# Grid graph convolution with group norm and gate: sums taken from the neighbour adds, three kinds of chunks, three slots of x

**Profiler page.** The page is one execution under the profiler, slowest core; times in us unless marked ns, Lnnn a source line. Parts: engine busy times, 40 slices in busy tenths (PEclk is TensorE's granted clock), DMA queues, the critical chain, the costliest instruction groups (busy, mean ns, idle before and its releaser), DMA issues.

```text
span 821.4 us, 8936 instructions
## 1 busy us (share of the span) xinstructions
PE 780.0 (95%) x2036; PEld 361.0 (44%) x2036; DVE 740.1 (90%) x874; ACT 696.4 (85%) x627; POOL 515.0 (63%) x768
## 2 busy tenths in 40 slices
PE   0489999999999999999999999999999999999997
PEld 0234444444444444444444444444444444444443
DVE  6889999999898889899888989888989888999997
ACT  1799998999899999899998999899999999999620
POOL 0455766576766677676667676667676667767651
PEclk9999999999999999999999999999999999999999
DMA  8969999999999999999999999999999999996547
GB/s 360 428 271 338 397 375 390 391 390 375 397 371 370 387 397 397 366 375 399 391 395 402 382 392 357 402 387 370 407 409 382 391 381 393 390 379 259 230 173 288
DMA packets 28961, 302.52 MB, mean 368 GB/s; under 512 B 3344, under 2 KB 3984, under 8 KB 4752
## 3 DMA queue, kind: packets, MB, share of 16 engines
q1 hardware_dynamic: 14688, 151.33, 49.7%
q10 hardware_dynamic: 14256, 151.00, 43.9%
HBM read 151.32 MB, written 150.99 MB: 368 GB/s over the span
## 4 chain that ended last, share of the span: by engine, by line
PE 94%; DVE 2%; DMA 2%; ACT 1%; issue 1%; SPq 0%; DVEq 0%
PE ps L563 62%; PE ps L566 29%; DMA x_ring<-in_x 2%; DVE sums L477 1%; ACT junk_xx L228 1%; PE ps_gate L539 1%; PE ps_gate L543 1%; PE ps_mean L527 1%; PE ps_gate L534 0%; PE ps_gate L547 0%; ACT junk_x L214 0%; DVE s_buf L397 0%; DVE x_ring L424 0%; DVE s_buf L401 0%; SPq L181 0%
## 5 line engine op out<-in xcount | busy, mean ns | idle before, releaser
L563 PE MATMUL ps<-s_buf,w_scaled 128*128 128x512 f32 x1152 | 562.1, 607 | 0.0
L563 PEld LDWEIGHTS ps<-s_buf,w_scaled 128*128 128x128 f32 x1152 | 204.6, 191 | 208.3 <-issue 208.0
L566 PE MATMUL ps<-x_ring,w_plus_eye 128*128 128x512 f32 x564 | 288.8, 594 | 0.0
L228 ACT ACTIVATE junk_xx<-x_ring,moments 128x3072 bf16<-128x3072 f32 x96 | 273.9, 2853 | 2.1
L214 ACT ACTIVATE junk_x<-x_ring 128x3072 bf16<-128x3072 f32 x90 | 248.7, 2763 | 21.6 <-ACT x_ring L270 20.2
L424 DVE SCALAR_TENSOR_TENSOR x_ring<-ps,bias,x_ring 128x1536 f32<-128x1536 f32 x98 | 177.7, 1813 | 4.9 <-PE ps L563 4.3
L401 DVE TENSOR_TENSOR s_buf<-x_ring 128x1536 f32<-128x1536 f32 (+1 forms) x98 | 170.4, 1738 | 0.0
L566 PEld LDWEIGHTS ps<-x_ring,w_plus_eye 128*128 128x128 f32 x564 | 107.4, 191 | 135.4 <-issue 135.4
L411 DVE TENSOR_TENSOR s_buf<-s_buf,x_ring 128x1520 f32<-128x1520 f32 (+1 forms) x98 | 166.5, 1699 | 0.1
L270 ACT ACTIVATE x_ring<-ps,bias 128x1536 f32<-128x1536 f32 x94 | 143.3, 1525 | 27.0 <-PE ps L566 26.4
L397 DVE TENSOR_TENSOR s_buf<-x_ring 128x1520 f32<-128x1520 f32 x94 | 163.8, 1743 | 0.0
(11 more groups left out here) (44 smaller groups left out, 376.2 us busy)
## 6 DMA issues: line engine op xcount, KB each, us to landing
x_ring<-in_x SPq DMA_DIRECT2D x96, 1536.0 KB, 10.0
out<-x_ring ACTq DMA_DIRECT2D x93, 1536.0 KB, 8.7
out<-x_ring ACTq DMA_DIRECT2D x6, 768.0 KB, 3.3
fc<-in_fc SPq DMA_DIRECT2D x2, 64.0 KB, 11.1
gcn_w<-in_gcn_w SPq DMA_DIRECT2D x1, 64.0 KB, 12.2
eye<-in_eye SPq DMA_DIRECT2D x1, 64.0 KB, 11.8
mean_mix<-in_mean_mix SPq DMA_DIRECT2D x1, 64.0 KB, 11.6
gcn_b<-in_gcn_b SPq DMA_DIRECT2D x1, 0.5 KB, 11.8
```

The costliest lines, as they stand in the source:

```text
L228: nc.scalar.activation(junk_xx[:, :], x_flat(u, j * TPIX, TPIX), ACT.Square, bias=column(moments, u, 1), accum_out=column(squares, u, THIR ...
L563: last = nc.tensor.matmul(bank, w_scaled[u % 2][:, :], s_buf[k % SBUFS][:, b * BANK:(b + 1) * BANK], start=True, stop=not on_act(t, k))
L566: last = nc.tensor.matmul(bank, w_plus_eye[u % 2][:, :], x_flat(u, k * CPIX + b * BANK, BANK), start=False, stop=True)
```

**Old kernel.**

| | before |
|---|---|
| time, median of 3 runs (lowest to highest) | 822.53 us (822.41 to 823.63) |
| the profiled execution's own time; its span | 823.26 us; 821.4 us |
| busy: TensorE, VectorE, ScalarE, GpSimd | 780.0 (95%), 740.1 (90%), 696.4 (85%), 515.0 us (63%) |
| granted TensorE clock, mean | 0.997 |
| DMA moved; mean rate | 302.52 MB; 368 GB/s |
| highest rate in a slice (40 slices of the span) | 428 GB/s |
| load of a third of x, issue to landing, median | 10.0 us |
| store of a third, issue to landing, median | 8.7 us |
| store of half a third (last image), median | 3.3 us |

**Computes.**

```python
# x: (32 images, 128 channels, 96, 96), fp32
def _gn(v, G=32, eps=1e-5):              # groups of 4 channels
    m = mean(v over group); s = var(v over group)
    return (v - m) / sqrt(s + eps)

def _L0_conv_ref(x, w_fc1, w_fc2, gcn_w, gcn_b):
    y = x.mean(axis=(2, 3))
    y = sigmoid(relu(y @ w_fc1.T) @ w_fc2.T)
    xg = x * y[:, :, None, None]          # gate per image and channel
    # edges of the 96 x 96 grid: from above, from the left, from itself;
    # norm = 1/sqrt(deg(src)*deg(dst)), 1/3 inside, other values along the edges
    xw = xg.reshape(b, c, n).transpose(0, 2, 1) @ gcn_w
    out = segment_sum(xw[:, src] * norm, dst) + gcn_b
    return out back in (b, c, h, w)

result = x + _L0_conv_ref(_gn(x), w_fc1, w_fc2, gcn_w, gcn_b)
```

**Modification.**

- **Sums.** VectorE's first add becomes a `scalar_tensor_tensor` whose accumulator gives the sum of what it wrote; it works on thirds (2,976 or 3,072 pixels) in place of chunks. The sum of x is put together from the three accumulators, the sum of the top and the bottom row, and a difference of two pixels. ScalarE's sum pass is gone.
- **Squares** are taken around a shift, the mean of the first third, and corrected later by the square of mean minus shift.
- **Three kinds of chunks** of 1,024 pixels, three each per image, in three PSUM buffers of two banks. MIXED: TensorE adds x by a second matmul, ScalarE evacuates. ADDED: VectorE evacuates and adds x. SEEDED: ScalarE first writes x into PSUM, the matmul accumulates onto it, ScalarE evacuates. The middle third gets one neighbour add, the outer thirds two.
- **Slots** of x fall from four to three; s is now two buffers of a whole image. The last image is stored in thirds too.
- Hidden layer, scaled weights and bias move from VectorE to ScalarE, the weights plus identity to GpSimd. The loop over images is unrolled.

```diff
-    SLOTS = 4
-    CHUNKS = 6
-    ROWS = H // CHUNKS
-    CPIX = ROWS * W
-    BANKS = CPIX // BANK
-    PE_ADDS_X = (1, 3, 5)
-    SBUFS = 6
+    SLOTS = 3
+    BANKS = 2
+    CPIX = BANK * BANKS
+    KINDS = 3
+    ORDER = (0, 1, 3, 2, 6, 4, 7, 8, 5)
+    CHUNKS = len(ORDER)
+    SEEDED, ADDED, MIXED = 0, 1, 2
...
-            def sum_third(t, u, j):
-                act.wait_ge(x_in[j], t * 16 + 16)
-                act.wait_ge(sums_done, t * THIRDS + j)
-                nc.scalar.activation(junk_x[:, :], x_flat(u, j * TPIX, TPIX), ACT.Identity,
-                                     accum_out=column(sums, u, THIRDS, j)).then_inc(sums_done, 1)
+            def take_shift(t):
+                if t < 2:
+                    act.wait_ge(shift_mixed, t + 1)
+                else:
+                    act.wait_ge(squares_mixed, t)
+                nc.scalar.activation(of(shift, t), mixes(t - 1, MIXED_SHIFT), ACT.Identity,
+                                     scale=2.0 * PIX / (2 * TPIX - 2 * W)).then_inc(shift_ready, 1)
...
+            def seed(t, q):
+                act.wait_ge(x_in[ORDER[q] // THIRDS], 16 * (t + 1))
+                if t or q:
+                    before = (t, q - KINDS) if q >= KINDS else (t - 1, q - KINDS + CHUNKS)
+                    act.wait_ge(act_took, act_takes(*before))
+                else:
+                    act.wait_ge(seeded, 1)
+                nc.scalar.activation(ps_chunk(q), x_chunk(t, q), ACT.Identity).then_inc(seeded, 1)
...
+            for t in range(-2, IMAGES):
+                now, soon, later = t >= 0, 0 <= t + 1 < IMAGES, t + 2 < IMAGES
+                if now:
+                    take(t, 0)
+                    seed(t, 3)
+                if soon:
+                    square(t + 1, 1)
+                if now:
+                    take(t, 2)
+                if soon:
+                    take_moments(t + 1)
+                    square(t + 1, 2)
+                if now:
+                    take(t, 3)
+                    seed(t, 6)
+                    store(t, 0)
+                if soon:
+                    guess_rstd(t + 1)
+                if now and later:
+                    take_shift(t + 2)
+                if now:
+                    take(t, 5)
+                if soon:
+                    take_hidden(t + 1)
+                if now:
+                    take(t, 6)
+                if soon:
+                    exp_gate(t + 1)
+                    seed(t + 1, 0)
+                    scale_weights(t + 1)
+                if later:
+                    if t < 0:
+                        take_shift(t + 2)
+                    square(t + 2, 0)
+                if soon:
+                    take_bias(t + 1)
+                if now:
+                    take(t, 8)
+                    store(t, 2)
+                    store(t, 1)
...
+            def add_up(t, j):
+                dve.wait_ge(x_in[j], 16 * (t + 1))
+                if t >= 2:
+                    dve.wait_ge(chunk_mixed, (t - 2) * CHUNKS + (4, None, 8)[j])
+                first = W if j == 0 else j * TPIX
+                n = (j + 1) * TPIX - first
+                done = first_summed if j == 0 else rest_summed
+                nc.vector.scalar_tensor_tensor(out=s_flat(t, first, n), in0=x_flat(t, first, n), scalar=1.0,
+                                               in1=x_flat(t, first - W, n), op0=ALU.mult, op1=ALU.add,
+                                               accum_out=stat(t, j)).then_inc(done, 1)
...
+            def add_up_and_left(t):
+                dve.wait_ge(x_in[0], 16 * (t + 1))
+                dve.wait_ge(x_in[1], 16 * (t + 1))
+                if t >= 2:
+                    dve.wait_ge(chunk_mixed, (t - 1) * CHUNKS)
+                nc.vector.scalar_tensor_tensor(out=s_flat(t, TPIX, TPIX), in0=x_flat(t, TPIX - W, TPIX), scalar=1.0,
+                                               in1=x_flat(t, TPIX - 1, TPIX), op0=ALU.mult, op1=ALU.add,
+                                               accum_out=stat(t, 1)).then_inc(rest_summed, 1)
...
+            add_up(0, 0)
+            for t in range(-1, IMAGES):
+                now, soon, later = t >= 0, t + 1 < IMAGES, t + 2 < IMAGES
+                if soon:
+                    add_up_and_left(t + 1)
+                    add_up(t + 1, 2)
+                    sum_end_rows(t + 1)
+                if now:
+                    take(t, 1)
...
+                if later:
+                    add_up(t + 2, 0)
+                if soon:
+                    take_dev(t + 1)
+                    take_var(t + 1)
+                take(t, 4)
+                if soon:
+                    refine_rstd(t + 1)
+                    add_left(t + 1, 0)
+                    scale_gate(t + 1)
+                take(t, 7)
+                if soon:
+                    add_left(t + 1, 2)
...
+            def mix_chunk(t, q, after):
+                k, kind = ORDER[q], q % KINDS
+                j = k // THIRDS
+                pe.wait_ge(w_ready, t + 1)
+                pe.wait_ge(s_ready[j], S_STEPS[j] * (t + 1))
+                before = (t, q - KINDS) if q >= KINDS else (t - 1, q - KINDS + CHUNKS)
+                if kind == SEEDED:
+                    pe.wait_ge(seeded, t * 3 + q // KINDS + 2)
+                elif before[0] >= 0 and kind == ADDED:
+                    pe.wait_ge(dve_took, dve_takes(*before))
+                elif before[0] >= 0:
+                    pe.wait_ge(act_took, act_takes(*before))
...
+                    last = nc.tensor.matmul(bank, w_scaled[t % 2][:, :], s_flat(t, pixel, BANK),
+                                            start=kind != SEEDED, stop=kind != MIXED, skip_group_check=kind == SEEDED)
+                    if kind == MIXED:
+                        last = nc.tensor.matmul(bank, w_plus_eye[t % 2][:, :], x_flat(t, pixel, BANK),
+                                                start=False, stop=True)
```

More of the change, by code:

```diff
@@ L37, in gated_grid_gcn, with act_takes, dve_takes @@
     TROWS = H // THIRDS
-    PE_ADDS_X = (1, 3, 5)
-    SBUFS = 6
-    LEAD = 4
+    BANK = 512
+    BANKS = 2
[4 more added lines that the diff above has]
+    SEEDED, ADDED, MIXED = 0, 1, 2
     K_EDGE = float(np.sqrt(1.5) - 1.0)
     K_CORNER = float(np.sqrt(4.5) - 1.5)
[L47 to L57, removed]
+    STATS = 8
+    def act_takes(t, q):
+        return t * 6 + sum(p % KINDS != ADDED for p in range(q + 1))
+    def dve_takes(t, q):
+        return t * 3 + sum(p % KINDS == ADDED for p in range(q + 1))
     ctx = ExitStack()
@@ L67, in gated_grid_gcn @@
         x_ring = sb("x_ring", [CH, SLOTS * PIX])
-        s_buf = [sb(f"s_buf{n}", [CH, CPIX]) for n in range(SBUFS)]
-        junk_x = sb("junk_x", [CH, TPIX], bf16)
-        junk_xx = sb("junk_xx", [CH, TPIX], bf16)
+        s_buf = [sb(f"s_buf{n}", [CH, PIX]) for n in range(2)]
+        junk = sb("junk", [CH, TPIX], bf16)
         gcn_w = sb("gcn_w", [CH, CH])
@@ L79, in gated_grid_gcn @@
         gcn_b = sb("gcn_b", [CH, 1])
[L80 to L99, removed]
+        stats = sb("stats", [CH, IMAGES * STATS])
+        means_junk = sb("means_junk", [CH, 5])
+        dev_junk = sb("dev_junk", [CH, 5])
+        squares_junk = sb("squares_junk", [CH, THIRDS])
+        moments = sb("moments", [CH, IMAGES])
+        shift = sb("shift", [CH, IMAGES])
+        offset = sb("offset", [CH, IMAGES])
+        offset_sq = sb("offset_sq", [CH, IMAGES])
+        dev = sb("dev", [CH, IMAGES])
+        minus_var = sb("minus_var", [CH, IMAGES])
+        logv = sb("logv", [CH, IMAGES])
+        guess = sb("guess", [CH, IMAGES])
+        vgg = sb("vgg", [CH, IMAGES])
+        newton = sb("newton", [CH, IMAGES])
+        rstd_3 = sb("rstd_3", [CH, IMAGES])
+        pooled = sb("pooled", [CH, IMAGES])
+        hidden = sb("hidden", [CH, IMAGES])
+        expz = sb("expz", [CH, IMAGES])
+        expz1 = sb("expz1", [CH, IMAGES])
+        gate = sb("gate", [CH, IMAGES])
+        scale = sb("scale", [CH, IMAGES])
+        bias = sb("bias", [CH, IMAGES])
         edge = [sb(f"edge{n}", [CH, H, 2]) for n in range(2)]
@@ L133, in gated_grid_gcn @@
         edge_steps = sem("edge_steps")
-        vertical_done = sem("vertical_done")
-        s_summed = sem("s_summed")
-        s_ready = sem("s_ready")
+        lefts_added = sem("lefts_added")
+        edges_up = sem("edges_up")
+        s_ready = [sem(f"s_ready{j}") for j in range(THIRDS)]
+        S_STEPS = (3, 2, 1)
+        seeded = sem("seeded")
         chunk_mixed = sem("chunk_mixed")
-        out_ready = [sem(f"out_ready{k}") for k in range(CHUNKS)]
+        act_took = sem("act_took")
@@ L159, in columns, with x_flat @@
[L159 to L174, removed]
+        def x_flat(t, pixel, n):
+            return x_ring[:, t % SLOTS * PIX + pixel:t % SLOTS * PIX + pixel + n]
@@ L176, in gated_grid_gcn, with stat, mixes @@
+        def stat(t, n, count=1):
+            return stats[:, t * STATS + n:t * STATS + n + count]
+        T0, T1, T2, ROWS, ENDS, SQUARES = range(6)
```

(160 more changed lines are left out.)

397 lines of the change are left out of this document (173 added, 224 removed).

**Effect.** The edit cost 7.1% of the run time.

| | before | after |
|---|---|---|
| time, median | 822.51 us (822.41 to 823.63) | 881.68 us (879.82 to 895.78) |
| ratio of after to before | | 1.0708, 95% interval 1.0694 to 1.0722 |
| the profiled execution's span | 821.4 us | 879.8 us |
| granted TensorE clock, mean | 0.997 | 0.946 |
| busy: TensorE, VectorE, ScalarE, GpSimd | 780.0, 740.1, 696.4, 515.0 us | 752.9, 692.0, 622.3, 476.1 us |

The change made the kernel 7% slower, although every engine works less and the transfers land sooner. One of the four executions of the changed kernel (895.78 us) ran in a slower state and is left out of the ratio.

A forecast was written before the change was run, and what follows sets the result against it. VectorE's order with its waits, and transfers, were to set about 23.4 us an image: 0.9 us saved times 32 is 29 us, start and end roughly cancelling, giving 793 us, range 762 to 832.

The forecast's parts named there:

- Fewer matmuls: On TensorE: x-adding matmuls fall from nine to six an image, 2.6 us less, so an image could run in 21.7 us.
- VectorE's work unchanged, ScalarE's less: Per image, VectorE keeps about 22 us of work; ScalarE falls from 22.1 to about 20 us.
- VectorE idle for one or two us an image: On VectorE: the chain of small steps still makes it idle for one or two us an image.
- Three slots of x: Reload of a third of x waits for its store, looping with VectorE's first add: about 845 us; slower 0.22.
- An earlier start that pays for a longer end: At the kernel's ends: starting before all sums and storing two thirds at the very end cancel roughly.
- ScalarE's round of evacuations and seeds through the PSUM buffers: Rival in the follow-ups: this round through three PSUM buffers sets the pace; above 860 us with the mean's matmul moved.

**Why the prediction was wrong.**

The forecast was 793 us, about 23.4 us an image, with three chances in four of a faster kernel; the time was 881.68 us against 822.51. The main cause is the place of one small matmul. TensorE works in the order of its program, and the mean of the next image stands after the first bank of the third chunk. There TensorE waited 2.79 us an image for VectorE's two adds and a reduction, and VectorE then waited 2.9 us for the fourth chunk, which stands behind the mean. The two waits close a loop of 25.0 us an image, over the 24.4 us of the kernel before. In two images of three the granted clock also fell after TensorE's idle stretch (0.63 in the 3 us behind it), and the image took about 26.7 us. Averaged over the 30 steps from the second image on, an image cost 26.2 us in place of 24.4 us, which makes some 52 of the 59 us that were lost; the rest lies at the start and the end.

The loop is shown by opening it where late loads can't interfere. With the transfers halved (half of each third loaded and stored, so that half of the output is missing), moving that matmul two chunks later, with ScalarE's read of its result behind the third pass of squares, took the kernel from 876.47 to 772.54 us, one execution each. With all transfers, moving it, and one wait of GpSimd for a load, took it from 881.68 to 847.93 us.

- **Fewer matmuls: right.** Six matmul records of 0.436 us less were to leave TensorE about 21.7 us of work an image. With the mean moved two chunks later and the transfers halved, TensorE and VectorE were busy 97% and 95%, and an image took 22.5 us (772.54 us in all): 21.9 us of work on TensorE.
- **VectorE's work unchanged, ScalarE's less: right.** VectorE was busy 692.0 us (21.6 us an image; the forecast was 22), ScalarE 622.3 us (19.4; 20). Taking the sums with the add cost VectorE little: the two adds of 3,072 elements with an accumulator take 3.36 and 3.48 us, the plain one of 3,040 elements 3.32 us, and the accumulator's read 0.08 us.
- **"VectorE idle for one or two us an image": this step failed.** VectorE was idle 3.4 us in an image of 25.0 us and about 5.1 us in one of 26.7 us (the step less its 21.6 us of work). The forecast's idle time was that of a kernel in which the sums came two images ahead, while TensorE always had work. The change makes the sums of the next image out of adds that run during the present one, and the matmul that needs them was put at a fixed place in TensorE's order. Comparing when each input of that matmul is ready with when TensorE comes to it could have shown it: VectorE made two adds and the reduction from 406.61 to 413.64 us, 7.0 us, and TensorE, 4.3 us after their start, stood at the mean at 410.95 us.
- **The clock: left out.** The trace of the kernel before gave no reason to count it (granted 0.997), but a forecast with idle time on TensorE has to. Matmuls put into the wait left steps of 25.0 us where steps of 26.7 us had been; so the lowered clock is worth about 1.7 us in two of three images, some 35 us in all, and the order by itself (25.0 for 24.4 us) some 17 us. The totals of these runs, 908.22 us and, with GpSimd's early wait for the loads moved, 869.34 us, don't show this by themselves, since late loads added time of their own. The Trainium skill, on its page "TensorE: Matmul & The Clock Gate" (What's actually happening), says that a TensorE left idle goes from 2.4 to 1.2 GHz; the trace agrees in the fall behind idle time and in the level: a granted clock of 0.63 in the 3 us behind the idle stretch, and 0.50 within them.
- **Three slots of x: the danger was seen, but it was not what bound.** The way to the other side that the forecast named was a third of x waiting for its store, at 25 us an image. With half the transfers the changed kernel took 876.47 us, 0.6% less, with the same steps; that some of its images do take 25.0 us is chance. The loads bind as soon as images come at 25.0 us or less: with TensorE's wait filled, six images were held by a late load (908.22 us); with the mean alone moved, every second image waited 8 us for GpSimd, which was itself held on a load (914.56 us); with GpSimd's wait for that load moved too, VectorE waited for the loads (847.93 us, still 3.2% over the kernel before). So the better place of the mean that was tried did not reach 793 us either. Why the loads are late there is open. Images of 22.6 us would move about 420 GB/s (302.8 MB over 32 images), and the best slice before was 428; but at 25.0 us they ask about 378 GB/s, less than the 385 that the kernel before moved with four slots and without VectorE or GpSimd waiting for loads. That points to the slots, and it is not shown: a fourth slot wasn't tried (a slot is 36,864 bytes a partition).
- **An earlier start that pays for a longer end: not there.** The first chunk's matmul began at 36.5 us, at 35.6 us before, and from the last matmul's end to the end of the span it is 9.4 us, 5.6 us before.

ScalarE's round of evacuations and seeds through the PSUM buffers, which could also have set the pace, is ruled out as the limit by the kernel at 22.5 us an image, which has the same evacuations and seeds.

**What to carry to other kernels.**

When a change moves where a value is made, write down for the first instruction that uses it, on an engine that works in order, when it is reached and when its inputs are there; a small instruction in the wrong place stops everything behind it. Look for pairs of such waits on two engines: a loop of them sets a pace that no engine's busy time shows. And after a limit falls, ask which transfer was just in time at the old pace: here moving the mean alone was harmful and halving the transfers alone useless, and only both together showed what they were worth. The best complete kernel of these runs, 847.93 us, is still slower than the one before.

**What the runs showed of the hardware that was not expected.**

A GpSimd instruction that starts beside one of VectorE's adds ends just after the add, however small it is. In the changed kernel a single element took 3.23 us beside an add (timeline):

```profile
417.74 3.26 DVE L435 SCALAR_TENSOR_TENSOR s_buf<-x_ring 128x2976 f32<-128x2976 f32 x1 [2.91 <-PE ps L608]
...
417.82 3.23 POOL L371 TENSOR_TENSOR corner<-x_ring,moments 128x1 f32<-128x1 f32 x1
```

The GpSimd instruction ends at 421.05 us, the add at 421.00 us. In the kernel before, a single element was held over two adds that followed each other at once, to 342.80 us:

```profile
339.37 1.73 DVE L411 TENSOR_TENSOR s_buf<-s_buf,x_ring 128x1520 f32<-128x1520 f32 x1
339.37 3.43 POOL L330 TENSOR_SCALAR top<-x_ring 128x1 f32<-128x1 f32 x1
341.01 1.73 DVE L397 TENSOR_TENSOR s_buf<-x_ring 128x1520 f32<-128x1520 f32 x1
```

Beside VectorE's evacuation, which has one input in PSUM, GpSimd is not held: in the changed kernel a 96-element add at 402.30 us took 0.39 us while the evacuation ran from 402.18 to 403.46 us. So where an instruction falls decides its length. Halving one column of 96 elements took 358 ns (median) in the kernel before, where the trace has it beside an evacuation (338.18 us), and 3,333 ns in the changed one, where it runs beside an add, with the same operands (lines of that operation, before and after, with count, shortest/median/longest ns, first and last start):

```profile
L327 POOL TENSOR_SCALAR half_col<-x_ring x32: 349/358/1757, 19.2 to 776.2; 128x96 f32<-128x96 f32 x32
```

```profile
L347 POOL TENSOR_SCALAR half_col<-x_ring x32: 3329/3333/3392, 14.3 to 827.8; 128x96 f32<-128x96 f32 x32
```

The Trainium skill, on its page "GPSIMD Engine Reference" (1. Specifications), says that GpSimd contends with VectorE instructions that have two inputs in SBUF; the trace agrees, with 3.23 us for one element beside such an add and 0.39 us for 96 beside the evacuation. With adds of a third (3.3 to 3.5 us) in place of a chunk (1.7 us) one add holds GpSimd twice as long, and in the run with the mean moved alone such holds turned a late load into 8 us of TensorE's time.
